# Two attention stages run as one program, with the second stage's opening placed inside the first stage's last batch

## The chip, the cores and the metric

The kernel runs on one core of one Trainium2 chip. The metric is the device time of one execution in microseconds (us); before the change the median of 3 runs is 3936.12 us (3927.42 to 3939.21). Engines are named as in the profile: PE is TensorE's matmul queue and PEld its weight loads, DVE is VectorE, ACT is ScalarE, POOL is GpSimd, and SP is the SyncE queue, which issues every DMA of this kernel.

## The reference

The layer works on x of 16 batches x 512 rows x 256 channels, with 16 heads of 16 channels, in two stages. Everything is fp32.

```python
# cross stage: keys and values come from a context of 1601 rows
x = x + tanh(g_xattn) * attention(layernorm(x), ctx)        # Wq, Wk, Wv, Wo and biases
# expert stage: self attention over 512 rows; each of its four weights depends on the batch
pooled = layernorm(x).mean(rows);  logits = relu(pooled @ gw1.T + gb1) @ gw2.T + gb2
top_vals, top_idx = top_k(logits, 2);  gates = softmax(top_vals)
proj(x) = x @ Wm.T + sum_k gates[k] * ((x @ V[idx_k].T) * S[idx_k]) @ U[idx_k].T + b
x = x + tanh(g_ffn) * proj_o(attention(proj_q(x), proj_k(x), proj_v(x)))
```

The expert stage of batch 0 reads only rows that the cross stage of batch 0 has written. Nothing in it needs the cross stage of batch 15.

## The kernel before

`flamingo_layer` calls `run_stage` twice, for the cross stage and then for the expert stage. Each call allocates its own SBUF tensors, eight PSUM banks (`bank0` to `bank6` and `heads`) and semaphores, and opens an `nc.Block()` of its own, so that all five engines meet at a barrier between the stages. The DRAM tensor `after_cross` carries the rows from one stage to the other.

Inside a stage, `ORDER` is a hand-written list of words for one batch, one word for one operation; every engine walks through the same list and does its part of each operation. The words are: `x` ("max", one 128x512 tile of scores in two banks on PE at L694, reduced to row maxima on DVE at L1009), `r` ("MS", DVE splits the maxima of a group of heads into three bf16 parts, L1046 to L1054), `M` (PE transposes them, ACT copies them into the stacked queries `qst`), `s` ("S", scores again, transposed and with the maximum subtracted, PE L755, exponential on ACT L875), `p` ("PV", probabilities times values into `heads`, PE L818), `h` ("HC", ACT copies `heads`), `o`, `a`, `O` (transposes and output projection, PE L704, L773, L713; DVE L1015, L1017, L1022), `q`, `k`, `v` (projections of the next batch, L783, L794, L723), `X`, `t` (transposes and statistics of the batch after next), and in the expert stage `H`, `l`, `g`, `c` (the choice of experts: fifteen small dependent DVE operations with one POOL operation among them, then `coef`) and `w` ("W", the batch's own weights: PE L735, DVE L1035). Four groups of heads make a batch; `kst` and `qst` hold the stacked bf16 parts of keys and queries, which go to DRAM (`write_parts`) and come back by DMA (`fill`). PE hands a bank over with `tile_full` or `ring_full`, the reader frees it with `tile_done` or `ring_free`; all engines run strictly in their own order, so one operation that waits holds everything behind it.

A stage begins with `opening` and `prologue`, which do the first batches' normalisation, weights, projections, parts and first maxima with nothing else to overlap, loops over the batches, and ends with `tail`. In the last batch the words with a batch in the future drop out, so that only S, PV, maxima and output work is left.

Of the kernel before, what the change touches and what calls it, by code (L numbers as in the profile page):

```python
# [32 lines left out]
F32 = mybir.dt.float32  # L33
# [6 lines left out]
KEYS = 1601  # L40
# [48 lines left out]
}  # L89
EARLY = {True: 8, False: 2}  # L90
# [3 lines left out]
class Uses:  # L94


    def __init__(self, plans, members):
        self.loc, self.total = {}, {}
# [47 lines left out]
class Stage:  # L146


    def __init__(self, cross):
# [11 lines left out]

        self.by_dve, self.by_pool = ([-1, 0, 2], [1, 3]) if cross else ([-1, 0], [])
# [22 lines left out]
        self.place({op: banks for op, _, banks in here})  # L185
# [70 lines left out]
    def place(self, steady):  # L256
# [3 lines left out]
        self.banks, self.freed = {}, {}  # L260
        held, entered = [None] * BANKS, None
        turn = 0
        for kind, ops in self.plans.items():
# [3 lines left out]
            for op in ops:  # L267
                users = [uses for uses in (self.tiles, self.jobs) if op in uses.loc[kind]]
# [6 lines left out]
                else:  # L275
                    where[op] = steady[op]
                freed[op] = [held[k] for k in where[op]]
                for i, k in enumerate(where[op]):
                    held[k] = (users[0], users[0].loc[kind][op] + i)
            self.banks[kind], self.freed[kind] = where, freed  # L280
            held = [h and (h[0], h[1] - h[0].total[kind]) for h in held]
            if kind == "first":
                entered = list(held)

    def batch_of(self, b, op, where):

        if isinstance(where, str):
            if where == "tail":
                return b
# [4 lines left out]
def run_stage(nc, st, sems, x_in, x_out, ctxT, w, stacks, tag):  # L294
# [7 lines left out]
    ctx = ExitStack()  # L302
    with ctx:
# [3 lines left out]
        def sem(name):  # L307
            return sems.enter_context(nc.semaphore(f"{tag}_{name}"))


        psum = [ctx.enter_context(nc.psum_tensor(f"{tag}_bank{i}", [128, 512], F32)) for i in range(BANKS)]
        heads = ctx.enter_context(nc.psum_tensor(f"{tag}_heads", [128, 512], F32))

        xt = sb("xt", [128, QT, C])
        xT = sb("xT", [128, CC, T])
        xres = sb("xres", [128, QT, C])
        xo = sb("xo", [128, QT, C])
        qf = sb("qf", [128, CC, T])
        kf = [sb(f"kf{i}", [128, CC, 512]) for i in range(2)]
        rest = sb("rest", [128, CC, 512])  # L320

        parts = [sb(f"parts{i}", [128, 3, CC, 512], BF16) for i in range(2)]
        kst = sb("kst", [128, G, 2, 2, st.keys], BF16)
        qst = sb("qst", [128, G, 2, 2, T], BF16)
        vs = sb("vs", [128, NK, C])
# [1008 lines left out]
```

## Time and profile before

| | |
|---|---|
| median of 3 runs | 3936.12 us |
| time of the profiled execution | 3933.76 us |
| its span | 3932.0 us |
| PE / DVE / ACT / POOL busy | 95% / 82% / 71% / 27% |
| one steady batch of the cross stage | 167.0 us |
| one steady batch of the expert stage | 65.7 us |
| last PE work of the cross stage | 2781.4 us |
| first S of the expert stage's batch 0 | 2866.5 us |

The profile lists for each engine how long it was busy, and the trace every instruction with its start, its duration and what ended the idle time before it. "PEclk" is the share of full clock that TensorE was granted.

### The profile page before, as it was taken

What the parts mean: (1) busy time and instruction counts of PE and PEld (TensorE: products, weight loads), DVE (VectorE), ACT (ScalarE), POOL (GpSimd) and SP (SyncE); (2) the same over time, 40 slices, a digit from 0 to 9 for tenths busy, and PEclk for the clock granted to TensorE, in tenths of its full rate; (3) what the DMA queues carried; (4) which work ended last, traced back from release to release, by engine and by line L of the source; (5) the groups of instructions that cost most, each with busy time, mean ns of one, the idle gap of its engine ahead of it and who ended that gap; (6) DMA issues with size and microseconds to landing.
All of it is one profiled execution on the core that took longest, in us unless ns stands there. A gap on an engine that the chain in (4) does not pass through costs nothing. (4 is left out here: it accounts for less than half of the span.)

```text
span 3932.0 us, 93385 instructions
## 1 busy us (share of the span) xinstructions
PE 3743.8 (95%) x27456; PEld 1415.5 (36%) x27456; DVE 3223.8 (82%) x6133; ACT 2799.0 (71%) x5155; POOL 1049.6 (27%) x1427
## 2 busy tenths in 40 slices
PE   5999999999999999999999999998489999999998
PEld 2333333333333333333333333332234444444443
DVE  7888888888888888888888887885288888888885
ACT  1777777777777777777777776777257777777776
POOL 4312213121231312213122131200234343434340
PEclk7999999999999999999999999999689999999999
DMA  6343333433434334233433334310233333333331
GB/s 175 97 108 88 97 95 101 110 96 94 101 89 112 101 100 101 83 96 104 110 87 98 93 101 97 99 45 12 83 104 126 114 125 115 124 116 124 116 117 50
DMA packets 279889, 393.48 MB, mean 100 GB/s; under 512 B 50146, under 2 KB 201954, under 8 KB 279522
## 3 DMA queue, kind: packets, MB, share of 16 engines
q1 hardware_dynamic: 279522, 388.78, 36.0%
q8 instruction: 206, 3.38, 0.4%
q14 instruction: 161, 1.32, 0.1%
HBM read 217.72 MB, written 170.97 MB: 99 GB/s over the span
## 5 line engine op out<-in xcount | busy, mean ns | idle before, releaser
L1009 DVE TENSOR_REDUCE cross_mxp<-cross_bank 128x1 f32<-128x512 f32 (+1 forms) x3328 | 2002.8, 664 | 351.9 <-PE cross_bank L694 337.5
L875 ACT ACTIVATE cross_prob<-cross_bank 128x512 f32<-128x512 f32 (+1 forms) x3328 | 1727.4, 603 | 528.2 <-PE cross_bank L755 506.8
L755 PE MATMUL cross_bank<-cross_qst,cross_kst 64*128 64x512 bf16 (+1 forms) x6656 | 911.8, 380 | 10.7 <-ACT cross_prob L875 8.1
L818 PE MATMUL cross_heads<-cross_prob,cross_vp 128*32 128x512 f32 x6656 | 867.1, 605 | 0.6 <-ACT cross_prob L875 0.3
L1009 DVE TENSOR_REDUCE expert_mxp<-expert_bank 128x1 f32<-128x512 f32 x1024 | 634.8, 683 | 83.9 <-PE expert_bank L694 76.8
L694 PE MATMUL cross_bank<-cross_kst,cross_qst 64*128 64x512 bf16 (+1 forms) x4096 | 615.6, 338 | 60.8 <-DVE cross_mxp L1009 41.0
L875 ACT ACTIVATE expert_prob<-expert_bank 128x512 f32<-128x512 f32 x1024 | 528.0, 611 | 169.4 <-PE expert_bank L755 166.4
L1179 POOL COPY cross_vp<-cross_vs 128x208 f32<-128x208 f32 x256 | 82.2, 368 | 1640.4 <-DVE cross_vs L1027 1041.5
L694 PEld LDWEIGHTS cross_bank<-cross_kst,cross_qst 64*128 64x128 bf16 x4096 | 176.4, 94 | 798.1 <-DVE cross_mxp L1009 499.5
L755 PEld LDWEIGHTS cross_bank<-cross_qst,cross_kst 64*128 64x128 bf16 (+1 forms) x6656 | 292.7, 96 | 465.7 <-DVE cross_mxp L1009 166.9
L755 PE MATMUL expert_bank<-expert_qst,expert_kst 64*128 64x512 bf16 (+1 forms) x2048 | 280.4, 381 | 12.5 <-DVE expert_mxp L1009 5.0
L818 PE MATMUL expert_heads<-expert_prob,expert_vp 128*32 128x512 f32 x2048 | 262.1, 607 | 3.1 <-issue 3.1
L818 PEld LDWEIGHTS cross_heads<-cross_prob,cross_vp 128*32 128x32 f32 x6656 | 143.2, 108 | 302.4 <-issue 190.6
L723 PE MATMUL cross_bank<-cross_wv,cross_cT 128*128 128x256 f32 (+1 forms) x832 | 208.1, 393 | 0.0
L794 PE MATMUL cross_bank<-cross_cT,cross_wk 128*128 128x512 f32 (+1 forms) x512 | 204.3, 528 | 0.5
L694 PE MATMUL expert_bank<-expert_kst,expert_qst 64*128 64x512 bf16 x1024 | 174.7, 388 | 9.6 <-DVE expert_mxp L1009 3.3
L723 PEld LDWEIGHTS cross_bank<-cross_wv,cross_cT 128*128 128x128 f32 (+1 forms) x832 | 147.4, 187 | 50.2 <-issue 15.4
L478 POOL CAST cross_parts<-cross_kf 128x1024 bf16<-128x1024 f32 (+1 forms) x60 | 51.3, 855 | 337.6 <-ACT cross_kf L911 337.3
L755 PEld LDWEIGHTS expert_bank<-expert_qst,expert_kst 64*128 64x128 bf16 (+1 forms) x2048 | 81.5, 94 | 161.2 <-ACT expert_prob L875 54.5
L487 POOL TENSOR_TENSOR cross_parts<-cross_rest,cross_parts 128x1024 bf16<-128x1024 f32 (+1 forms) x75 | 134.4, 1792 | 13.5 <-POOL cross_parts L484 13.5
L911 ACT ACTIVATE cross_kf<-cross_bank,cross_bk 128x512 f32<-128x512 f32 (+1 forms) x128 | 74.2, 594 | 67.8 <-PE cross_bank L794 62.4
L694 PEld LDWEIGHTS expert_bank<-expert_kst,expert_qst 64*128 64x128 bf16 x1024 | 44.7, 94 | 204.9 <-DVE expert_mxp L1009 105.1
(174 smaller groups left out, 3175.7 us busy)
## 6 DMA issues: line engine op xcount, KB each, us to landing
cross_k<-cross_parts SPq DMA_DIRECT2D x276, 256.0 KB
cross_kst<-cross_k SPq DMA_DIRECT2D x126, 400.2 KB, 6.5
cross_cT<-in_ctxT SPq DMA_DIRECT2D x16, 1601.0 KB, 8.6
cross_kst<-cross_k SPq DMA_DIRECT2D x128, 200.1 KB, 7.4
cross_q<-cross_parts SPq DMA_DIRECT2D x96, 256.0 KB
expert_q<-expert_parts SPq DMA_DIRECT2D x96, 256.0 KB
expert_k<-expert_parts SPq DMA_DIRECT2D x96, 256.0 KB
cross_qst<-cross_q SPq DMA_DIRECT2D x128, 128.0 KB, 3.9
```

What stands on the lines that cost most here:

```text
L478: eng.tensor_copy(out[:, 0], src).then_inc(split, 1)
L487: eng.tensor_tensor(out[:, 2], r, out[:, 1], ALU.subtract).then_inc(split, 1)
L694: mm = pe.matmul(psum[banks[e]][:, i * CW[c]:(i + 1) * CW[c]], qst[r:r + 64, g, hp, 0, 128 * qt:128 * qt + 128], kst[r:r + 64, g, hp, 0, 5 ...
L723: mm = pe.matmul(slot[0:KR[kt], 256 * i:256 * i + 256], cT[:, c, 128 * kt:128 * kt + KR[kt]], wT["v"][:, c, :], start=(c == 0), stop=(c == ...
L755: mm = pe.matmul(psum[banks[e]][0:KR[kt], :], kst[r, g, hp, half, 128 * kt:128 * kt + KR[kt]], qst[r, g, hp, half, :], start=(half == 0), ...
L794: mm = pe.matmul(out, wT["k"][:, c, 128 * m:128 * m + 128], cT[:, c, 512 * k:512 * k + CW[k]], start=(c == 0), stop=(c == CC - 1))
L818: mm = pe.matmul(heads[32 * j:32 * j + 32, :], vp[g % 2][0:KR[kt], kt, VW * j:VW * j + 32], prob[s % NPROB][0:KR[kt], hp, e, :], start=(kt ...
L875: act.activation(prob[s % NPROB][0:KR[kt], hp, e, :], psum[banks[e]][0:KR[kt], :], ACT.Exp)\
L911: done = act.activation(kf[c % 2][:, m, 0:CW[c]], src, ACT.Identity, bias=bk[:, m:m + 1])
L1009: dve.tensor_reduce(out, seen, AX.X, ALU.max).then_inc(ring_free, 1)
L1179: last = pool.tensor_copy(vp[g % 2][:, :, VW * j:VW * j + D], vs[:, :, D * (J * g + j):D * (J * g + j + 1)])
```

## The change

Both stages become one program with one block and one set of buffers. `stage_parts` (formerly `run_stage`) returns the pieces of each engine's program, and `flamingo_layer` strings them together. A table, `MEET`, says after which PV of the last cross batch which operations of the expert opening and prologue stand; all of them find a place in the last batch (and its tail). `place_all` gives the operations of that stretch the least recently used PSUM banks. The expert stage uses the cross stage's tensors: its main weights and `u` lie in the context's tensor `cT`, `v` and the scaled `u` in the columns of `kst` from 512 on, whose rows are now 1602 wide. Constants that both stages share are made once. The expert's ten small loads (biases, gate, gating weights) are issued at the very start, behind the first context.

```diff
+MEET = """
+    2 t
+    10 X X H
+    11 l
+    14 g
+    15 c
+    20 w w
...
+    25 q
+    26 k
...
+    47 x
+    49 r M
+    51 x x
+"""
...
+def meeting(cross, expert):
+    coming = [("opening", op) for op in [("stats",)] + expert.plans["opening"]]
+    coming += [("prologue", op) for op in expert.plans["prologue"]]
+    after = {int(line.split()[0]): line.split()[1:] for line in MEET.strip().splitlines()}
+    mine = [(kind, op) for kind in ("last", "tail") for op in cross.plans[kind]]
...
+        if op[0] == "PV" and (kind == "tail" or cross.turn[op] == 0):
+            for word in after.pop(op[1], []):
+                kind2, op2 = coming.pop(0)
...
-            cT = xT
-            wall = sb("wall", [128, 4, CC, C])
...
+            flat = shared["cT"][:].rearrange("p c k -> p (c k)")
+            wm = flat[:, 0:4 * CC * C].rearrange("p (n c o) -> p n c o", n=4, c=CC)
...
+            uc = [kst[:, 0, i // 2, i % 2, T:T + 2 * C].bitcast(F32) for i in range(4)]
...
+            "kst": sb("kst", [128, G, 2, 2, KEYS + 1], BF16),
...
+        @block.sync
+        def _(sp):
...
+            start()
+            small_weights()
+            run()
+            first_input()
+            main_weights()
+            last_batch()
+            second_input()
+            low_rank_weights()
+            first_parts()
+            rows_before_last()
+            cross_residual()
+            first_stacks()
+            cross_last()
+            sp.wait_ge(cross.signals["stored"], 16 * B)
+            run_experts()
...
+        @block.scalar
+        def _(act):
...
+            start()
+            start_experts()
+            constants()
+            prologue()
+            run()
+            for st, where, b, op in met:
+                if st is expert and op == ("Q", 0):
+                    constants_experts()
+                (one if st is cross else expert_one)(where, b, op)
+            run_experts()
+            tail()
...
+        @block.gpsimd
+        def _(pool):
...
+            run()
+            pack(1)
+            layernorm(0)
+            cross_residual()
+            gate_exponential(0)
+            pack(2)
+            scale_u(0)
+            pack(3)
+            layernorm(1)
+            cross_last()
+            gate_exponential(1)
+            pack_experts()
+            scale_u(1)
+            run_experts()
```

At three places the order of an engine's rows is shown, first as it was and then as it is; in the changed kernel shared tensors have lost their stage's prefix. The first is DVE in the last cross batch, during the maxima of its last group, before:

```order
L1009 TENSOR_REDUCE cross_mxp<-cross_bank 128x1 x22
L1015 RECIPROCAL cross_rden<-cross_bank 128x16
L1017 TENSOR_TENSOR cross_attn<-cross_bank,cross_rden 128x4x64
L1009 TENSOR_REDUCE cross_mxp<-cross_bank 128x1 x2
L1009 TENSOR_REDUCE cross_mxp<-cross_bank 128x4 x2
L1009 TENSOR_REDUCE cross_mxp<-cross_bank 128x1 x24
L1022 TENSOR_TENSOR cross_xo<-cross_xres,cross_bank 128x512
```

The same place of DVE now (L1181 is the reduction, L1207 a W, L546 to L555 the split of Q or K into parts):

```order
L1207 TENSOR_TENSOR expert_wall_o<-cT,bank 128x512
L1181 TENSOR_REDUCE cross_mxp<-bank 128x4 x2
L1181 TENSOR_REDUCE cross_mxp<-bank 128x1 x4
L546 CAST parts<-qf 128x1024
L549 TENSOR_TENSOR rest<-qf,parts 128x1024
L552 CAST parts<-rest 128x1024
L555 TENSOR_TENSOR parts<-rest,parts 128x1024
L1181 TENSOR_REDUCE cross_mxp<-bank 128x1 x10
L546 CAST parts<-kf 128x1024
L549 TENSOR_TENSOR rest<-kf,parts 128x1024
L552 CAST parts<-rest 128x1024
L555 TENSOR_TENSOR parts<-rest,parts 128x1024
```

The four W and the two splits, which stood alone in the expert's prologue, stand among the reductions. The second place is PE at the end of the cross stage, before:

```order
L755 MATMUL cross_bank<-cross_qst,cross_kst 65x512 x4
L818 MATMUL cross_heads<-cross_prob,cross_vp 32x512 x8
L704 MATMUL cross_bank<-cross_ident,cross_hsb 128x128 x4
L773 MATMUL cross_bank<-cross_ident,cross_attn 128x128 x8
L713 MATMUL cross_bank<-cross_wo,cross_attnT 128x256 x8
L303 UNCONDITIONAL_BRANCH
L668 UNCONDITIONAL_BRANCH
L773 MATMUL expert_bank<-expert_ident,expert_xt 128x128 x8
L799 MATMUL expert_bank<-expert_pooled,expert_gw 64x1 x2
L730 MATMUL expert_bank<-expert_gw,expert_hid 1x8
```

The same place of PE now (L825 is a maxima tile, L888 an S, L953 a PV, L897 the M of group 0, L868 a W):

```order
L953 MATMUL heads<-prob,vp 32x512 x4
L897 MATMUL bank<-identb,mparts 128x128 x8
L888 MATMUL bank<-qst,kst 65x512 x4
L953 MATMUL heads<-prob,vp 32x512 x8
L825 MATMUL bank<-kst,qst 128x512 x4
L835 MATMUL bank<-ident,hsb 128x128 x4
L906 MATMUL bank<-ident,attn 128x128 x8
L844 MATMUL bank<-wo,attnT 128x256 x8
L825 MATMUL bank<-kst,qst 128x512 x4
L888 MATMUL bank<-qst,kst 128x512 x4
L868 MATMUL bank<-kst 128x256 x4
```

The output projection of batch 15 is followed at once by the maxima and the first S of the expert's batch 0. The third place is ACT at the start of the program, before:

```order
L855 ACT_TABLE_LOAD
L855 ACTIVATE cross_gate<-cross_gate 128x1
L900 ACTIVATE cross_xT<-cross_bank 128x512 x2
L906 ACTIVATE cross_qf<-cross_bank,cross_bq 128x512 x2
L911 ACTIVATE cross_kf<-cross_bank,cross_bk 128x512 x6
```

ACT at the start now:

```order
L998 ACT_TABLE_LOAD
L998 ACTIVATE cross_gate<-cross_gate 128x1
L998 ACTIVATE expert_gate<-expert_gate 128x1
L1051 ACTIVATE xT<-bank 128x512 x2
L1057 ACTIVATE qf<-bank,cross_bq 128x512 x2
L1062 ACTIVATE kf<-bank,cross_bk 128x512 x6
```

The tanh of the expert's gate, which waits for all ten small loads, now stands ahead of the first copy of the transposed input.

## Rows read from the trace of the kernel before

**Rows 1.** The page, part 1: busy us, share and instructions.

```profile
PE 3743.8 (95%) x27456; PEld 1415.5 (36%) x27456; DVE 3223.8 (82%) x6133; ACT 2799.0 (71%) x5155; POOL 1049.6 (27%) x1427
```

**Rows 2.** Windows of a steady cross batch: stretch, length; busy PE, PEld, DVE, ACT, POOL; clock, DMA.

```profile
2087.26:2127.01 39.75, 39.73 (x288) 12.70 (x284) 33.16 (x59) 30.41 (x57) 12.89 (x18) 1.00 0.44 124
2127.01:2165.65 38.64, 37.14 (x290) 11.52 (x288) 35.09 (x59) 29.35 (x55) 12.62 (x11) 1.00 0.27 77
2165.65:2209.91 44.26, 44.19 (x346) 16.96 (x340) 36.68 (x71) 34.22 (x67) 12.79 (x19) 1.00 0.52 116
2209.91:2254.25 44.34, 44.34 (x354) 18.49 (x352) 36.79 (x66) 32.19 (x61) 0.00 (x0) 1.00 0.30 78
```

**Rows 3.** Windows of the last cross batch, up to its last PV.

```profile
2596.26:2636.12 39.86, 35.08 (x270) 10.39 (x264) 32.78 (x59) 27.71 (x53) 5.30 (x12) 0.91 0.18 42
2636.12:2676.22 40.10, 36.18 (x278) 10.75 (x276) 33.04 (x60) 27.28 (x52) 1.29 (x4) 0.87 0.01 2
2676.22:2718.33 42.11, 37.82 (x318) 12.38 (x312) 33.72 (x61) 32.96 (x63) 1.29 (x4) 1.00 0.00 1
2718.33:2771.20 52.87, 45.02 (x344) 11.97 (x340) 3.10 (x10) 42.03 (x81) 2.77 (x4) 0.97 0.06 21
```

**Rows 4.** Timeline, PE from the cross stage's end: start, duration, what, idle before.

```profile
2775.02 6.41 PE L713 MATMUL cross_bank<-cross_wo,cross_attnT 128*128 128x256 f32 x16 [0.78 <-ACT cross_attnT L898]
...
2799.24 1.94 PE L773 MATMUL expert_bank<-expert_ident,expert_xt 128*128 128x128 f32 x8 [17.81 <-DVE expert_sv L978]
...
2866.48 1.06 PE L755 MATMUL expert_bank<-expert_qst,expert_kst 64*128 64x512 bf16 x4
```

**Rows 5.** Timeline, DVE in the expert's opening.

```profile
2788.76 1.41 DVE L954 BATCH_NORM_STATS2 expert_stats<-expert_xt 128x6 f32<-128x256 f32 x4 [2.22 <-DMA expert_xt<-after_cross]
...
2803.29 0.15 DVE L1032 TENSOR_TENSOR expert_lg<-expert_gb,expert_bank 1x8 f32<-1x8 f32 x1 [4.15 <-PE expert_bank L730]
...
2807.28 0.22 DVE L1092 TENSOR_SCALAR expert_gates<-expert_gates,expert_top 1x8 f32<-1x8 f32 x1
```

**Rows 6.** Window of the expert's opening and first projections.

```profile
2796.00:2832.40 36.40, 19.83 (x64) 13.49 (x64) 14.83 (x35) 4.76 (x11) 5.46 (x7) 0.69 0.14 45
```

**Rows 7.** Timeline, PE operations of the expert stage at full clock.

```profile
2825.91 3.62 PE L723 MATMUL expert_bank<-expert_wall,expert_xT 128*128 128x256 f32 x16
...
2928.58 0.60 PE L694 MATMUL expert_bank<-expert_kst,expert_qst 64*128 64x512 bf16 x4
...
2937.80 1.99 PE L735 MATMUL expert_bank<-expert_uc,expert_vw 128*128 128x256 f32 x8
...
2940.97 1.88 PE L783 MATMUL expert_bank<-expert_xT,expert_wall 128*128 128x512 f32 x4
```

**Rows 8.** Timeline: two PV of the last batch; last split and first expert maximum.

```profile
2706.82 1.92 PE L818 MATMUL cross_heads<-cross_prob,cross_vp 128*32 128x512 f32 x16
...
2746.79 1.07 PE L818 MATMUL cross_heads<-cross_prob,cross_vp 128*32 128x512 f32 x8
...
2831.12 1.23 DVE L487 TENSOR_TENSOR expert_parts<-expert_rest,expert_parts 128x1024 bf16<-128x1024 f32 x1
...
2850.30 2.02 PE L694 MATMUL expert_bank<-expert_kst,expert_qst 64*128 64x512 bf16 x8 [1.31 <-DMA expert_kst<-expert_k]
```

**Rows 9.** Timeline, SP: the first of the expert's ten small loads.

```profile
2788.78 1.16 SPq L507 DMA_DIRECT2D expert_sv<-in_e_s  x1
```

**Rows 10.** The chain of work that ended last: landing of the last small load.

```profile
2794.97 3.04 DMA expert_gb<-in_e_gb
```

**Rows 11.** Timeline, start of the program: context load, first copy of ACT.

```profile
5.65 0.43 SPq L509 DMA_DIRECT2D cross_cT<-in_ctxT  x1
...
13.01 0.60 ACT L900 ACTIVATE cross_xT<-cross_bank 128x512 f32<-128x512 f32 x1 [3.05 <-PE cross_bank L773]
```

**Rows 12.** Groups by form: S of the cross stage; mean ns of one.

```profile
L755 PE MATMUL cross_bank<-cross_qst,cross_kst 64*128 64x512 bf16 x3072 | 589.8, 380 | 10.7 <-ACT cross_prob L875 8.1 <-DVE cross_mxp L1009 1.7 <-ACT cross_qst L896 0.5
L755 PE MATMUL cross_bank<-cross_qst,cross_kst 35*128 35x512 bf16 x3072 | 587.7, 379 | 0.0
```

More of the change, by code:

```diff
@@ L184, in __init__ @@
         self.jobs = Uses(self.plans, ("max", "OT", "O", "V", "lg", "W"))
-        self.place({op: banks for op, _, banks in here})
+        self.steady = {op: banks for op, _, banks in here}
+        self.banks, self.freed = {}, {}
     def first_maxima(self, v, opening):
@@ L254, in order, with users, place @@
         return out
[L256 to L263, printed above, removed]
+    def users(self, kind, op):
+        return [uses for uses in (self.tiles, self.jobs) if op in uses.loc[kind]]
+    def place(self, held, kinds, turn):
+        entered = None
+        for kind in kinds:
             where, freed = {}, {}
@@ new lines, in place_all @@
+def place_all(cross, expert, met):
+    held = cross.place([None] * BANKS, ("opening", "prologue", "first", "mid", "nearly"), 0)
+    held = [h and (h[0], h[1] + h[0].base(B - 1), True) for h in held]
+    age = {k: k for k in range(BANKS)}
+    now = BANKS
+    for st, where, _, op in met:
+        kind = kind_of(where)
+        users = st.users(kind, op)
+        if not users:
+            continue
+        n = 2 if op[0] in ("max", "S") else 1
+        banks = sorted(age, key=age.get)[:n]
+        st.banks.setdefault(kind, {})[op] = banks
+        st.freed.setdefault(kind, {})[op] = [held[k] for k in banks]
+        for i, k in enumerate(banks):
+            held[k] = (users[0], users[0].at(where, op) + i, True)
+            now += 1
+            age[k] = now
+    held = [h if h[0] not in (expert.tiles, expert.jobs) else (h[0], h[1] - h[0].base(0), False) for h in held]
+    expert.place(held, ("first", "mid", "nearly", "last", "tail"), 0)
@@ L435, in over_batches @@
             body(B - 2)
-            body(B - 1)
+            if not cross:
+                body(B - 1)
         def flags(b):
@@ L890, in tile_use @@
                             act.wait_ge(split_first, 4 * len(st.by_pool))
+                    elif not cross:
+                        act.wait_ge(earlier["split"], prior.splits_before(B))
                 act.wait_ge(tile_full, tiles.at(where, op) + 1)
+                if kind == "aT" and starts(b):
+                    act.wait_ge(earlier["ring_full"], prior.jobs.at("tail", ("O", 1)) + 1)
                 if kind == "M":
```

551 lines of the change are left out of this document (357 added, 194 removed).

## The prediction

> **What bounds the kernel now.** I read the page first: PE is busy 95% of the span, DVE 82%, ACT 71% [rows 1], an average over stretches that differ. Then I cut the span into windows. The bounds of those of the cross stage are the moments at which DVE starts a MS, the splitting of a group's maxima; four of them make a batch. A steady batch takes 39.75 + 38.64 + 44.26 + 44.34 = 167.0 us, with PE busy all but 1.6 of them [rows 2]. The last cross batch is different: PE is busy 35.1 of 39.9, 36.2 of 40.1, 37.8 of 42.1 and 45.0 of 52.9 us, although it has no projections of a next batch to do [rows 3]. There PE, DVE and ACT wait in turn for each other through seven banks.
>
> The timeline shows what follows. The last output projection starts on PE at 2775.02 and takes 6.41 us, to 2781.43; the first S of the expert stage starts at 2866.48 [rows 4]. These 85.05 us hold the barrier, the expert's loads, its choice of experts, weights, projections, the way of the parts through DRAM, and the first maxima, one after the other: a chain of latencies in which PE works little and at the lower clock. Eight transposes take 1.94 us there [rows 4].
>
> **What the change removes.** The whole chain between the last O and the first S leaves that place. What stays between them are two maxima tiles, which stand right ahead of the S; four tile halves take 0.60 us on PE [rows 7], so with the hand-over I leave 1 us. Gain: 85.05 - 1 = 84.0 us. The wait of the cross tail itself (heads copied, transposed, normalised, transposed) stays as it is.
>
> **What it adds to the last cross batch.** On PE, at full clock: four W, of which two take 1.99 us, so 4.0; Q and K, four matmuls each 1.88, so 3.8 and 3.8; V 3.6 [rows 7]; two sets of transposes, 1.94 at the lower clock [rows 4], so about 1 each; the tiny products of the choice of experts, about 0.7 for each of two batches; eight maxima tiles at 0.30, 2.4 [rows 7], and one M, about 0.6. Of the sum of 22 us, 13.3 fall into the first three windows, which DVE fills with maxima, and 9 into the fourth, where only S and PV are left.
>
> On DVE, whose work does not depend on PE's clock: the window from the first constants to the last split has 14.83 us of it [rows 6], the statistics add about 1.8 (1.41 and the aggregation) [rows 5], and the choice of experts is a chain that holds DVE from 2803.29 to 2807.50 [rows 5], by my estimate 1.6 us more than its instructions take. That is 18.2 us of occupied DVE in the first three windows. The eight maxima, the second choice and V fall into the fourth, where DVE is busy 3.1 of 52.9 us [rows 3]; they are covered by S and PV.
>
> **What this costs.** Two readings of the first three windows. In PE's terms: the same three windows of a steady batch have 12.0 us more PE work (121.1 against 109.1) and 5.4 us more DVE work (104.9 against 99.5) and take 122.65 instead of 122.07 us [rows 2, 3]. So PE work fits into the holes, nearly free, up to the amount added here. In DVE's terms it doesn't fit: 99.5 + 18.2 = 117.7 us. At the best share of DVE in any of these windows (35.09 of 38.64, 0.91) they need 129.6 us, 7.5 more; at the mean share of a steady batch (0.855) 137.6, 15.6 more [rows 2]. I take the middle, 12 us. What waits there is concrete: during the choice of experts and during each split (four operations that stand together) DVE frees no bank for 4 us, PE runs out of banks after two or three tiles, and ACT runs dry behind it.
>
> The fourth window: 45.0 + 9 us of PE work, less 0.6 that lies in the tail's wait, is 53.4. If PE fills it, it costs 0.6 us; at its present share of 0.85 it costs 10 [rows 3]. I take 5.
>
> A rule bears on these two terms. The Trainium skill (Perfetto Trace Analysis, Identifying the Most-Contended Engine) says that the matmul busy time is a poor measure of how near TensorE is to its limit, because its instructions are pipelined. Rows 2 and 3 agree: 12 us of "busy" come and go for 0.6 us. If the busy row were believed, the whole 22 us would be charged and the sum below would end 5 us later.
>
> **The new waits and their cover.** Expert maxima need the stacks in SBUF. Before, from the end of the last split (2832.35) to the first maximum (2850.30) it took 18 us [rows 8]. Now K's second tile stands behind the double PV at 2706.82, and the first maximum behind the PV at 2746.79 [rows 8]: 39 us, without the inserted work, against about 7 for K's copy and split plus 18. So 14 us of cover. SP's queue holds the write of the parts, the output rows of batch 14, the residual load and then the stacks, in that order; all but the last are free long before. DVE's wait for the main and low-rank weights has some 8 us of cover, estimated from the places of these operations in the list of the batch. If one of these covers is gone, PE stands at that place for the difference.
>
> **The start of the program.** ACT now does the expert gate's tanh, which waits for all ten small loads, before it copies the first transposed input. SP issues them behind the context load, from 6.08 on. In the gap the first was issued at 2788.78, the last had been issued at 2794.97 and landed 3.04 us later [rows 9, 10], 9.2 us in all: 15.3 here, and with the tanh 15.5 instead of 13.01 [rows 11], 2.5 us late. Q, its split, the parts and the first maxima all hang on that copy, so I charge 2.5 on the path. Bounds: 1, if the way of the parts at the start has slack that I do not see, and 6, if every issue takes the 1.16 us of the first.
>
> **The loops** stay as they are. The rows of `kst` are 1602 wide instead of 1601, so its second half starts at an even element; S tiles from the first half and from the odd second half take 380 and 379 ns now [rows 12], so the parity costs nothing and I charge nothing.
>
> **The sum.** 84.0 - 12 - 5 - 2.5 = 64.5 us less. The profiled execution took 3933.8 us, which is 2.4 below the median of the three runs and within their spread; 3933.8 - 64.5 = 3869 us.
>
> **Rivals.**
> Hidden: the holes of the last batch take nearly all of it, as they took the 12 us of PE. At DVE's best share and with PE filling the fourth window the charges are 7.5 + 0.6 + 1 and the time 3859; with a little more it reaches 3854. For it: the three windows of rows 3 have 22 us of idle DVE. Against it: DVE would have to be denser than in any steady window, with blocks of 4 us in the way.
>
> Exposed: a block of DVE work is not overlapped, since PE can't run ahead further than its banks, and a block of PE work (W, Q, K) isn't either, since it gives DVE no tile. If all of it is serial, the charge is 18.2 + 13.3 in the first three windows and 9 in the fourth: 40.5 instead of 17, and the time 3892. Half of that way is 3881. For it: the last batch already waits in turn. Against it: rows 2.
>
> A late operation: the cover of the stacks or of the weights is missing, and PE stands. If DVE reaches K's split 20 us late, 6 us are lost; a whole chain uncovered (18 us) gives 3887. It reaches 3900 only with a second wait of that size.
>
> Slower: the merged layout makes each cross batch slower, for instance because the two operands of S and maxima now lie elsewhere and its loads or DMAs collide. The whole gain of 64.5 us is gone when each of the 6656 matmuls of S takes 9.7 ns more than its 379 to 380, or each batch 4 us more. Rows 12 give no sign of a dependence on the place. It decides only above that price. 3946 or more.
>
> No effect: an in-order queue holds the expert's opening back until the cross stage is done, so that the gap reappears. I found no such wait in the order; 3925 to 3936.
>
> **How the numbers follow.** Forecast, charges of 10 to 27 us: 3859 to 3876 around 3869, chance 0.54. Hidden, below that: 0.15. Exposed or partly so, 3876 to 3892: 0.20. A late operation, 3887 to 3915: 0.06. Slower: 0.03. No effect: 0.02. The range for 8 in 10 takes in most of the hidden and of the exposed case: 3853 to 3889. Faster by over 0.3% (12 us, about what a measurement of this kernel can tell from no change) is all but the last two: 0.95; within 0.3%: 0.02; slower: 0.03.
>
> **What would show it.** From the last O of the cross stage to the first S of the expert's batch 0: about 1 us instead of 85. The three windows between the MS of the last batch: 134 us together instead of 122, with DVE busy 116 of them, and PE idle just behind the choice of experts and behind each split. The fourth: 58 instead of 53. PE's granted clock should not drop at the seam as it did. The first copy of ACT at 15.5 us instead of 13.0, the first maxima as much later. A steady cross batch of 167.0 and an expert batch of the same length as before. The prediction is wrong if the last batch grows by over 30 us, if an expert maximum waits for a DMA, or if a steady batch changes.

## The result and the profile after the change

The changed kernel takes 3892.69 us (median of four, 3889.76 to 3895.44) against 3932.85 us (3927.42 to 3939.21) of the kernel before, run on the same chip: ratio 0.99, 95% interval 0.9888 to 0.9913. The direction was forecast, the size was not: 3869 was predicted, and the time lies above the range that ended at 3889. The profiled execution took 3889.76 us, its span is 3888.0 us, 44.0 less than the span before. The page's first part (busy us, share, instructions), which answers to [rows 1]:

```profile
PE 3732.4 (96%) x27456; PEld 1405.8 (36%) x27456; DVE 3225.4 (83%) x6128; ACT 2796.5 (72%) x5155; POOL 1040.6 (27%) x1416
```

The work is that of before and the shares hardly move; the change has to be read in its stretches.

The gap between the stages is gone as forecast. The timeline of PE at the seam (start, duration, what, idle before), which answers to [rows 4]:

```profile
2818.25 1.12 PE L835 MATMUL bank<-ident,hsb 128*128 128x128 f32 x4
2821.26 1.94 PE L906 MATMUL bank<-ident,attn 128*128 128x128 f32 x8 [1.89 <-DVE attn L1189]
2823.97 5.82 PE L844 MATMUL bank<-wo,attnT 128*128 128x256 f32 x16 [0.78 <-ACT attnT L1049]
2829.73 0.39 PE L825 MATMUL bank<-kst,qst 64*128 64x512 bf16 x2
2830.68 0.39 PE L825 MATMUL bank<-kst,qst 64*128 64x512 bf16 x2 [0.56 <-DVE xo L1194]
2830.91 0.60 PE L888 MATMUL bank<-qst,kst 64*128 64x512 bf16 x4
```

The last output projection ends at 2829.79 and the first S starts at 2830.91: 1.12 us for the 85.05 of before. What the last cross batch pays is in its windows, cut as before at the moments at which DVE starts a MS (stretch, length; busy PE, PEld, DVE, ACT, POOL; clock, DMA), which answer to [rows 3]; the fourth row here ends at the expert's first MS, and the fifth starts with it and ends at the last PV, as the last of [rows 3] does:

```profile
2600.50:2641.48 40.98, 34.65 (x272) 10.04 (x268) 34.36 (x67) 28.31 (x53) 7.36 (x17) 0.96 0.36 92
2641.48:2689.64 48.16, 39.04 (x294) 11.42 (x292) 38.27 (x83) 28.79 (x56) 7.15 (x12) 0.89 0.07 23
2689.64:2757.24 67.60, 55.13 (x350) 18.65 (x344) 44.40 (x72) 35.78 (x67) 1.28 (x4) 0.90 0.14 47
2757.24:2807.99 50.75, 47.19 (x352) 15.91 (x350) 19.86 (x55) 38.45 (x76) 11.37 (x20) 0.97 0.25 68
2757.24:2817.36 60.12, 53.81 (x402) 17.56 (x400) 20.85 (x60) 45.55 (x88) 11.37 (x20) 0.95 0.21 58
```

The first three take 156.7 us instead of 122.1: 1.1 more in the first, 8.1 in the second, 25.5 in the third. DVE is busy 117.0 us in them, one more than the 116 forecast; the work was sized right, and what stands around it was not.

The 44.0 us, term by term: the seam -83.9; the three windows +34.7; from the last of these MS to the end of the last output projection 72.55 instead of 63.10 us, +9.45; the start and all before the last batch's first MS +4.2 (2600.50 against 2596.26); the expert stage from its first S to the end -8.4 (1057.1 against 1065.5). The last one nobody had forecast. It comes in small pieces: a steady expert batch takes 65.4 instead of 65.7 us, about 3 us in all; the last batch, from its first MS to the end, takes 76.8 instead of 81.0, most of it in the very last output projection, 3.69 instead of 6.58 us; and about 1 us lies in the first two batches. The part of the last batch comes and goes: the variants below, none of which touches it, take 76.9 to 82.3 us there.

How DVE and PE stand in each other's way in the third window is seen in two timelines. DVE, from the splitting of Q to that of K:

```profile
2725.01 0.69 DVE L546 CAST parts<-qf 128x1024 bf16<-128x1024 f32 x1 [3.43 <-ACT qf L1057]
2725.85 1.23 DVE L549 TENSOR_TENSOR rest<-qf,parts 128x1024 f32<-128x1024 f32 x1 [0.15 <-DVE parts L546]
2727.23 0.69 DVE L552 CAST parts<-rest 128x1024 bf16<-128x1024 f32 x1
2728.07 1.23 DVE L555 TENSOR_TENSOR parts<-rest,parts 128x1024 bf16<-128x1024 f32 x1
2729.44 3.88 DVE L1181 TENSOR_REDUCE cross_mxp<-bank 128x1 f32<-128x512 f32 x6
2738.23 2.48 DVE L1181 TENSOR_REDUCE cross_mxp<-bank 128x1 f32<-128x512 f32 x4 [4.91 <-PE bank L825]
2743.24 0.69 DVE L546 CAST parts<-kf 128x1024 bf16<-128x1024 f32 x1 [2.53 <-ACT kf L1062]
```

PE in the same stretch:

```profile
2721.61 1.98 PE L916 MATMUL bank<-xT,wq 128*128 128x512 f32 x4
...
2730.28 1.04 PE L888 MATMUL bank<-qst,kst 64*128 64x512 bf16 x4 [5.71 <-DVE cross_mxp L1181]
...
2734.81 2.62 PE L927 MATMUL bank<-xT,wk 128*128 128x512 f32 x4
...
2740.19 1.98 PE L927 MATMUL bank<-xT,wk 128*128 128x512 f32 x4
...
2748.50 1.04 PE L888 MATMUL bank<-qst,kst 64*128 64x512 bf16 x4 [4.36 <-DVE cross_mxp L1181]
```

The split is an instruction of DVE's in-order program right behind Q. So DVE first stands 3.43 us until ACT has copied Q, then splits for 4.29 us, and all that time it frees no bank: PE stands 5.71 us. Then PE does K, which gives DVE no tile, and DVE stands 4.91 us. At K the same again. PE comes back from each stop at its lower level, 1.2 GHz (clock 0.50; 1.00 before the first):

```profile
2718.00:2724.00 6.00, 6.00 (x32) 1.86 (x32) 1.29 (x2) 2.95 (x6) 1.28 (x4) 1.00 0.01 3
2730.00:2735.00 5.00, 4.65 (x19) 0.79 (x20) 3.21 (x6) 2.17 (x4) 0.00 (x0) 0.50 0.52 185
2748.00:2753.00 5.00, 4.50 (x19) 1.63 (x20) 4.24 (x8) 3.15 (x6) 0.00 (x0) 0.50 0.52 183
```

### The profile page after: what moved, and what is told of

Read it like the earlier page. It is cut to its first block, busy times and chain, and to the rows that moved or that the text cites. A ratio compares the mean times of both kernels' runs of the same rounds, so it can differ in the third digit from the quotient of the medians.

```text
span 3888.0 us, 93381 instructions
## 1 busy us (share of the span) xinstructions
PE 3732.4 (96%) x27456; PEld 1405.8 (36%) x27456; DVE 3225.4 (83%) x6128; ACT 2796.5 (72%) x5155; POOL 1040.6 (27%) x1416
## 4 chain that ended last, share of the span: by engine, by line
PE 90%; DVE 5%; ACT 2%; issue 1%; SPq 1%; DMA 1%; POOL 0%; DVEq 0%; ACTq 0%; POOLq 0%
PE heads L953 26%; PE bank L888 24%; PE bank L825 14%; PE bank L927 6%; PE bank L854 6%; PE bank L916 3%; PE bank L844 3%; DVE cross_mxp L1181 2%; PE bank L906 2%; PE bank L897 2%; PE bank L835 2%; PE bank L868 1%; ACT prob L1022 1%; DVE expert_mxp L1181 1%; DVE mparts L1220 1%
## 5 line engine op out<-in xcount | busy, mean ns | idle before, releaser
L1022 ACT ACTIVATE prob<-bank 128x512 f32<-128x512 f32 (+1 forms) x4352 | 2253.3, 607 | 716.4 <-PE bank L888 696.2
L1181 DVE TENSOR_REDUCE cross_mxp<-bank 128x1 f32<-128x512 f32 (+1 forms) x3328 | 2008.3, 664 | 354.9 <-PE bank L825 335.7
L888 PE MATMUL bank<-qst,kst 64*128 64x512 bf16 (+3 forms) x8704 | 1196.0, 380 | 33.4 <-DVE cross_mxp L1181 14.5
L953 PE MATMUL heads<-prob,vp 128*32 128x512 f32 (+1 forms) x8704 | 1132.8, 607 | 5.8 <-ACT qst L1047 2.9
L825 PE MATMUL bank<-kst,qst 64*128 64x512 bf16 (+1 forms) x5120 | 792.2, 347 | 73.8 <-DVE cross_mxp L1181 48.9
L1181 DVE TENSOR_REDUCE expert_mxp<-bank 128x1 f32<-128x512 f32 x1024 | 635.6, 683 | 97.9 <-PE bank L825 92.7
L888 PEld LDWEIGHTS bank<-qst,kst 64*128 64x128 bf16 (+3 forms) x8704 | 368.5, 95 | 631.1 <-ACT prob L1022 175.2
L825 PEld LDWEIGHTS bank<-kst,qst 64*128 64x128 bf16 x5120 | 222.0, 94 | 1003.7 <-DVE cross_mxp L1181 367.4
L953 PEld LDWEIGHTS heads<-prob,vp 128*32 128x32 f32 (+1 forms) x8704 | 189.9, 108 | 411.6 <-issue 271.9
L854 PE MATMUL bank<-wv,cT 128*128 128x256 f32 (+1 forms) x832 | 207.1, 391 | 0.0
L927 PE MATMUL bank<-cT,wk 128*128 128x512 f32 (+1 forms) x512 | 204.3, 528 | 0.5
L555 POOL TENSOR_TENSOR parts<-rest,parts 128x1024 bf16<-128x1024 f32 (+1 forms) x105 | 198.3, 1889 | 18.9 <-POOL parts L552 18.9
L1046 ACT ACTIVATE qst<-bank 32x1024 bf16<-32x1024 bf16 x128 | 129.9, 1015 | 48.2 <-PE bank L897 46.2
L546 POOL CAST parts<-kf 128x1024 bf16<-128x1024 f32 x75 | 66.8, 891 | 338.1 <-ACT kf L1062 336.6
```

The costliest lines, as they stand in the source:

```text
L555: eng.tensor_tensor(out[:, 2], r, out[:, 1], ALU.subtract).then_inc(split, 1)
L825: mm = pe.matmul(psum[banks[e]][:, i * CW[c]:(i + 1) * CW[c]], qst[r:r + 64, g, hp, 0, 128 * qt:128 * qt + 128], kst[r:r + 64, g, hp, 0, 5 ...
L854: mm = pe.matmul(slot[0:KR[kt], 256 * i:256 * i + 256], cT[:, c, 128 * kt:128 * kt + KR[kt]], wT["v"][:, c, :], start=(c == 0), stop=(c == ...
L888: mm = pe.matmul(psum[banks[e]][0:KR[kt], :], kst[r, g, hp, half, 128 * kt:128 * kt + KR[kt]], qst[r, g, hp, half, :], start=(half == 0), ...
L927: mm = pe.matmul(out, wT["k"][:, c, 128 * m:128 * m + 128], cT[:, c, 512 * k:512 * k + CW[k]], start=(c == 0), stop=(c == CC - 1))
L953: mm = pe.matmul(heads[32 * j:32 * j + 32, :], vp[g % 2][0:KR[kt], kt, VW * j:VW * j + 32], prob[s % NPROB][0:KR[kt], hp, e, :], start=(kt ...
```

## The experiments

All start from the changed kernel. The executions of one of them lie 4 to 18 us apart (the last section shows one cause), as much as most of the effects, so each is judged by the windows of its profiled execution, where an unchanged window repeats more closely: the first came out at 40.9 to 41.5 us in every kernel that keeps the changed order, the second at 48.1 to 48.3 wherever it was not touched, the third at 67.1 to 68.8. The window behind it repeats less well. Where its work was not touched it took 49.2 us at a granted clock of 1.00 (experiments 5 and 7), 50.8 at 0.97 and 51.9 at 0.93 (2 and 3). Each ratio is to runs of the kernel before made beside it. MS of the expert is written eMS.

| kernel | median us | ratio to before, 95% | second | third | last MS to eMS |
|---|---|---|---|---|---|
| changed | 3892.7 | 0.9888 to 0.9913 | 48.2 | 67.6 | 50.8 |
| 1 splits on POOL | 3884.0 | 0.9856 to 0.9896 | 48.1 | 54.2 | 50.8 |
| 2 splits narrow | 3883.6 | 0.9857 to 0.9891 | 48.3 | 60.0 | 51.9 |
| 3 PE's W, Q, K narrow | 3889.0 | 0.9861 to 0.9903 | 48.3 | 63.4 | 51.9 |
| 4 merged, not interleaved | 3924.5 | 0.9969 to 0.9992 | 36.1 | 42.0 | 128.6 |
| 5 choice dealt out | 3892.9 | 0.9886 to 0.9929 | 46.7 | 68.8 | 49.2 |
| 6 choice cut | 3889.2 | 0.9879 to 0.9925 | 42.1 | 67.1 | 50.8 |
| 7 = 1 and 3 | 3873.7 | 0.9826 to 0.9872 | 48.3 | 46.8 | 49.2 |
| 8 gate late | 3892.6 | 0.9885 to 0.9936 | 48.2 | 67.6 | 50.8 |
| 9 choice dealt out, product later | 3892.0 | 0.9874 to 0.9908 | 43.1 | 69.3 | 50.8 |
| 10 V narrow | 3899.3 (one run) | | 48.3 | 67.8 | 48.6 |
| 11 = 1, 8 and 9 | 3876.9 | 0.9835 to 0.9877 | 43.0 | 55.3 | 50.8 |

**1. The splits on POOL.** DVE's `start_one` splits for the cross stage alone, and POOL does the expert's two behind the packing of V for the last group:

```diff
-                if piece in st.by_dve:
+                if cross and piece in st.by_dve:
...
             pack(3)
+            split(-1)
+            split(0)
             layernorm(1)
```

> The two splits (Q and K parts) of expert batch 0 are made by POOL instead of DVE; nothing else is changed. In the changed kernel's third window of the last cross batch (from the maxima splitting of group 2 to that of group 3, 67.6 us against 42.1 before) DVE holds these two blocks for 8.2 us and stands 5.9 us in front of them for ACT's copies of Q and K. Theory 1 (DVE's blocks and the waits ahead of them starve PE of banks): the window falls by 10 to 14 us, to about 55, the fourth grows by 0 to 2, and the time is 3879 to 3884. Rival (PE's own added work, 12.6 us of W, Q and K in this window, stands serially with the maxima, because it gives DVE no tile): DVE's freed time turns into more waiting for PE, the window falls by at most 4, time 3888 to 3893. Second rival (POOL's slower split, 6.3 us against 4.1 in the same trace's steady batches, makes the stacks late): the first expert maximum waits for a DMA, and the fourth window grows by more than 3 us.

The third window:

```profile
2700.14:2754.35 54.21, 50.67 (x350) 17.60 (x344) 36.63 (x64) 35.54 (x67) 13.93 (x12) 1.00 0.15 46
```

PE's timeline around Q and K:

```profile
2732.11 1.98 PE L916 MATMUL bank<-xT,wq 128*128 128x512 f32 x4
2734.03 0.61 PE L825 MATMUL bank<-kst,qst 64*128 64x512 bf16 x4
...
2736.40 0.39 PE L825 MATMUL bank<-kst,qst 64*128 64x512 bf16 x2 [0.50 <-DVE cross_mxp L1181]
...
2738.53 1.99 PE L927 MATMUL bank<-xT,wk 128*128 128x512 f32 x4
...
2743.27 1.98 PE L927 MATMUL bank<-xT,wk 128*128 128x512 f32 x4
```

13.4 us less: the two stops of PE are gone, its clock is 1.00 in the whole window, and no maximum waits for a stack: the fourth window is the same, 50.8 us at the same clock. POOL's four operations take 1.04, 2.13, 1.04 and 2.13 us, as in a steady batch. Theory 1 holds for the splits, and its rival, 4 us at most, falls. The Trainium skill (SBUF — State Buffer, "SBUF: two separate sides") says that a GpSimd operation that reads SBUF and a DVE operation with two inputs from SBUF shut each other out, each for its whole length. Beside these splits DVE runs its maxima and one addition, which all read a PSUM bank, so the rule foresees no wait, and POOL's durations show none.

**2. The splits narrow, on DVE.** The parts of the other columns are left out.

```diff
+            if starts(b):
+                src, out, r = src[:, :, 0:8], out[:, :, :, 0:8], r[:, :, 0:8]
```

> The two splits of expert batch 0 stay on DVE at their places, with their waits, but work on 8 of 512 columns (so the parts of the rest of Q and K of that batch are left out and the output is not the reference's). DVE's busy time falls by about 7.5 us, the 5.9 us in front of ACT's copies stay. Theory 1: the third window falls by 6 to 9 us, time 3881 to 3886, less than with the splits on another engine, by the 5.9 us of waits. Rival (PE's work is serial): at most 3 us, time 3888 to 3892.

The third window:

```profile
2694.71:2754.66 59.95, 52.62 (x350) 17.89 (x344) 37.94 (x72) 35.76 (x67) 1.27 (x4) 0.97 0.15 51
```

7.7 us less, within the 6 to 9 expected. Most of DVE's work of splitting is gone, but the operations are still in its queue and stand there for ACT's copies, 3.43 and 2.53 us. The 5.7 us between this window and that of the first experiment are the price of these waits and of what is left of the two blocks, 1.3 us each.

**3. W, Q and K narrow on PE.**

```diff
...
+                        n = 16 if starts(b) else 512
-                        mm = pe.matmul(bank[:, :], wT["q"][:, c, 128 * m:128 * m + 128], xT[:, c, :],
+                        mm = pe.matmul(bank[:, 0:n], wT["q"][:, c, 128 * m:128 * m + 128], xT[:, c, 0:n],
...
```

> W, Q and K of expert batch 0 are computed on PE for the first 16 columns only (so most of the weights, Q and K of that batch are left out and the output is not the reference's); all instructions, waits, copies and splits keep their places and sizes. PE's added work in the third window falls from 12.6 to about 1.5 us. Theory 1 (DVE's blocks decide, PE's work lies in their shadow): the window falls by 3 to 5 us (the waits of DVE for ACT's copies shorten with it), time 3885 to 3889. Rival (serial PE work): the window falls by 10 to 12 us, time 3878 to 3882.

The third window:

```profile
2693.93:2757.28 63.35, 50.89 (x350) 18.30 (x344) 44.22 (x72) 35.87 (x67) 1.28 (x4) 0.84 0.15 50
```

4.3 us less. That is the number of theory 1, but both numbers had been set for a cut of 11 us. The narrow matmuls still take 5.2 us where the full ones took 12.8 (W 2.30, Q 1.24 and K 1.66 instead of 4.26, 3.97 and 4.61), so 7.6 us were cut. The window cut in two at the splitting of Q shows where they went, first in the changed kernel and then here:

```profile
2689.64:2725.01 35.37, 32.59 (x230) 11.43 (x224) 22.85 (x42) 23.99 (x45) 1.28 (x4) 1.00 0.00 1
2725.01:2757.24 32.23, 22.54 (x120) 7.22 (x120) 21.55 (x31) 11.79 (x23) 0.00 (x0) 0.79 0.30 98
2693.93:2724.61 30.68, 27.91 (x230) 10.37 (x224) 22.67 (x42) 23.98 (x45) 1.28 (x4) 1.00 0.00 1
2724.61:2757.28 32.67, 22.98 (x120) 7.93 (x120) 21.55 (x31) 11.89 (x23) 0.00 (x0) 0.69 0.29 97
```

In the first part, where W and Q stand, 4.7 us of PE's work are gone and the part is 4.7 us shorter: there the rival is right. In the second part, between DVE's two blocks and behind them, 3.0 us of K's work are gone and nothing is gained; PE is as busy as before, at a granted clock of 0.69 instead of 0.79. So only K lay in the shadow of the blocks, and theory 1 met its number for a part of its reason.

**4. Merged but not interleaved.** `meeting` appends all operations of the expert's opening behind the last output projection; SP and POOL follow in that order.

```diff
-            for word in after.pop(op[1], []):
-                kind2, op2 = coming.pop(0)
...
+            after.pop(op[1], None)
+    for kind2, op2 in coming:
```

> One program and one set of buffers as in the changed kernel, and the expert's loads as early, but all operations of the expert stage's opening, projections and first maxima stand behind the last output projection of the cross stage instead of among its last batch. Both theories of the last batch expect the three windows back at 122 us and the fourth at 53. The gap between the last output projection and the first S comes back without barrier, constants and loads: of the 85 us before, some 14 lie ahead of the first statistics there, so about 70 us. The start costs 4.2 as in the changed kernel. Time 3932.85 - 15 + 4 = 3922 (3914 to 3928). A share of the 8.4 us by which the expert stage itself was shorter than before may appear here too, if it comes from the merging and not from where its first operations stand: then 3914.

Its PE timeline at the seam, where the chain of before has come back in full view:

```profile
2776.92 6.43 PE L844 MATMUL bank<-wo,attnT 128*128 128x256 f32 x16 [0.78 <-ACT attnT L1049]
2790.55 1.94 PE L906 MATMUL bank<-ident,xt 128*128 128x128 f32 x8 [7.20 <-POOL xt L1347]
...
2798.81 0.56 PE L937 MATMUL bank<-expert_gates,expert_ones 1*128 1x8 f32 x2 [4.31 <-DVE expert_gates L1264]
2804.34 6.38 PE L868 MATMUL bank<-kst 128*128 128x256 f32 x16 [4.97 <-issue]
...
2832.02 1.94 PE L906 MATMUL bank<-ident,xt 128*128 128x128 f32 x8 [10.98 <-POOL xt L1347]
```

Expected 3922, measured 3924.5. The merging alone, with the loads early and the barrier gone, gives 0.2% (interval 0.9969 to 0.9992). The gap from the last output projection to the first S is 74.7 us, where about 70 were expected. The three windows take 118.1 us together, where the 122.1 of before were expected, and the fourth, up to the last PV, 47.84:

```profile
2723.53:2771.37 47.84, 44.55 (x344) 12.12 (x340) 3.10 (x10) 41.09 (x80) 2.79 (x4) 0.96 0.10 34
```

Against this kernel, which differs from the changed one in the order alone, the inserted work costs 38.6 us in the three windows (0.9, 12.1 and 25.6) and 12.3 in the fourth, more than against the kernel before. From the last batch's first MS to the expert's second it takes 263.3 us here and 239.7 in the changed kernel: 23.6 of the 35.9 us between the two spans are gained there. The other 4.9 lie in the start and 7.4 in the expert stage, of which 4.3 are in its last batch, the part that comes and goes. The steady expert batch takes 65.4 us here too, so that small gain comes from the merged layout or program; which part of it was not tried.

**5. The choice of experts dealt out**, three steps behind each cross maximum; `choose` now gives control back after each step:

```diff
+                if st is cross and op[0] == "max":
+                    choose_on(3)
```

> The choice of experts of expert batch 0, 15 steps of which each waits for the one before (4.2 us of DVE as one block), is dealt out: three steps behind each of the next maxima tiles of the cross stage. Same work, same engine. It concerns the second window of the last cross batch (from the maxima splitting of group 1 to that of group 2), which takes 48.2 us in the changed kernel against 40.1 before. Theory 1 (a block of DVE starves PE, the work itself fits): the window falls by 4 to 6 us to 42 to 44, and the time by as much, to 3887 to 3889. Rival (what costs there are the transposes, the first layer and the small products on PE, each waiting for ACT or DVE in turn): at most 1.5 us, time 3891 to 3893.

1.4 us less in the second window: here the rival is right, for a reason that it did not name. DVE has no block any more, but now PE stands, at the product that spreads the gates:

```profile
2678.96 0.35 PE L937 MATMUL bank<-expert_gates,expert_ones 1*128 1x8 f32 x2 [3.37 <-DVE expert_gates L1280]
```

The third window took 1.2 us more, all of it behind the splitting of Q, where nothing had been changed.

**6. The choice cut** to two small steps.

```diff
+                if starts(b):
+                    done(dve.tensor_scalar(top[:], lg[:], 0.0, None, ALU.mult))
+                    done(dve.tensor_scalar(gates[:, 1, :], lg[:], 1.0, None, ALU.mult))
+                    dve.sem_inc(gate_step, 13)
+                    return
```

> The choice of experts of expert batch 0 is left out but for two small steps (the gates of that batch are then not the reference's); the products, copies and coefficients around it stay. If the block of 4.2 us on DVE is what lengthens the second window, it falls from 48.2 to 42 to 44, as with the steps dealt out; what stays over 40.1 is the price of transposes, first layer and products. Rival: it falls by at most 1.5 us.

The second window:

```profile
2643.46:2685.52 42.06, 35.91 (x294) 11.26 (x292) 35.50 (x69) 28.52 (x56) 7.12 (x12) 0.96 0.08 26
```

6.1 us less: of the 8.1 us that the second window had grown, 6.1 are the choice, a block of about 4 us. Transposes, first layer, products and coefficients together cost 2, or 6 if the 36.1 us of experiment 4 are taken as the base.

**7. Splits on POOL and PE's work narrow**, the edits of 1 and 3.

> The splits on POOL as in the first experiment, where the third window took 54.2 us against 42.1 before, and W, Q and K of expert batch 0 computed for 16 columns only, as in the third one (output not the reference's). Theory 1 in its narrow form (DVE's blocks hid PE's work, and without them PE's work shows): the window falls by 8 to 11 us, to 43 to 46, more than the 4.3 us that the same cut gave with the splits on DVE. Rival (what is left is the order in which banks come free, or DVE's four W additions and ACT's four copies): the window falls by at most 5 us, to 49 or more.

The third window:

```profile
2697.43:2744.22 46.79, 43.26 (x350) 16.22 (x344) 36.48 (x64) 35.55 (x67) 13.96 (x12) 1.00 0.16 55
```

7.4 us less than experiment 1, just short of the 8 to 11 expected, but well over the rival's 5. Here too the cut was smaller than meant: W, Q and K take 4.78 us where they took 12.20 in experiment 1. So 7.4 us of PE's work less made the window 7.4 us shorter: without DVE's blocks all of it counts in full. The two cuts give more together (20.8) than one by one (13.4 and 4.3), by about the 3 us of K. 4.7 us over the 42.1 of before remain. That is what the narrow matmuls still take, but it was not taken apart (DVE's four additions of W are 2.8 us of work).

**8. The gate late.**

```diff
             start()
-            start_experts()
             constants()
             prologue()
+            start_experts()
```

> ACT computes the tanh of the expert's gate behind the operations of the cross stage's opening instead of ahead of them; nothing else changes. The first copy of ACT should come at 13.0 instead of 16.2 to 17.1 us. Theory (that copy is on the path of the start): the first splitting of maxima at 82.5 instead of 83.5 to 84.7, the distance to the second one 42.0 instead of 43.6 to 45.5, together 2.5 to 5 us, which is near what a comparison of the times can tell. Rival (the start waits for DMAs in any case, and the extra DMAs of the weights are what delays them): first splitting unchanged within 0.5 us.

ACT's timeline at the start, in the changed kernel:

```profile
17.03 0.20 ACT L998 ACTIVATE expert_gate<-expert_gate 128x1 f32<-128x1 f32 x1 [7.07 <-DMA expert_gb<-in_e_gb]
17.14 1.07 ACT L1051 ACTIVATE xT<-bank 128x512 f32<-128x512 f32 x2
```

And here:

```profile
13.53 0.60 ACT L1051 ACTIVATE xT<-bank 128x512 f32<-128x512 f32 x1 [3.19 <-PE bank L906]
```

The copy comes 3.6 us earlier, the first MS at 82.30 us, 1.1 to 2.7 earlier than in the ten profiles with the tanh ahead. The distance to the second MS stayed at 43.8, where 42.0 was expected, and the median did not move. So the first half of the theory holds and the second doesn't; what made 42.0 of before into 43.3 to 45.5 in most runs is open.

**9. The choice dealt out and its product two PV later**: the edit of 5, and

```diff
-    14 g
-    15 c
+    16 g
+    17 c
```

> The steps of the choice dealt out as in the experiment before, and the product that spreads the gates over the partitions moved on PE from behind PV 14 to behind PV 16, with the coefficients behind PV 17 instead of 15. With the steps dealt out alone the second window only fell from 48.2 to 46.7 us; there DVE had no block any more, but PE stood 3.4 us at that product, waiting for the gates. Theory (the chain's latency is what costs, wherever it is waited for; with two PV more of distance nobody waits): second window 42.5 to 44, third within 1 us of the 67.6 of the changed kernel. Rival (the 2.9 us of DVE work of the choice costs its length in any order): the window stays at 45 or more.

The second window and the two behind it:

```profile
2648.97:2692.05 43.08, 36.48 (x294) 11.21 (x292) 36.16 (x75) 28.54 (x56) 3.45 (x8) 0.96 0.09 26
2692.05:2761.33 69.28, 55.86 (x350) 18.86 (x344) 45.64 (x79) 35.83 (x67) 4.93 (x8) 0.88 0.14 46
2761.33:2812.10 50.77, 47.19 (x352) 15.91 (x350) 19.84 (x55) 38.48 (x76) 11.38 (x20) 0.97 0.24 68
```

5.1 us less in the second window, but 1.7 more in the third, over the 1 us allowed. 1.1 of it lie ahead of the splitting of Q, where the constants and coefficients, about 1.6 us of DVE, now stand; the rest lies behind it, as in experiment 5, where they had not moved. Net 3.4 us, too little to show in the median (3892.0).

**10. V narrow on PE**, 16 of 256 columns, a single execution.

```diff
+                            n = 16 if starts(b) else 256
-                                           cT[:, c, 128 * kt:128 * kt + KR[kt]], wT["v"][:, c, :],
+                                           cT[:, c, 128 * kt:128 * kt + KR[kt]], wT["v"][:, c, 0:n],
```

> V of expert batch 0 computed on PE for 16 of 256 columns (values of that batch left out, output not the reference's). This is 3.6 us of PE work at full clock in the fourth window (50.8 us from the maxima splitting of group 3 to that of the expert's group 0), where PE is busy 47.2 us and DVE only 19.9. Theory (there PE's work is the bound, and every us of it added costs one): the window falls by 3 to 3.6 us. Rival (the window is a chain of waits between PE and ACT, and PE's work lies in it as it lay in the steady windows): it falls by less than 1.5 us.

The window from the last MS to the expert's first:

```profile
2766.73:2815.28 48.55, 45.34 (x352) 14.97 (x350) 19.85 (x56) 38.48 (x76) 11.37 (x20) 0.96 0.26 72
```

The cut took 1.85 us of PE's busy time out of the window, less than meant, since V's narrow matmuls still take 2.13 us where the full ones took 3.99. The window fell by 2.2, at a granted clock of 0.96 for 0.97. Neither bound in us was met. The exchange is about one for one, but it is that of one execution, in a window that moves by 1 to 2 us with the granted clock.

**11. All three**: splits on POOL, choice dealt out with its product later, gate late.

> Three edits together: the splits of expert batch 0 on POOL, the choice of experts dealt out among maxima with its product two PV later, and the gate's tanh behind the cross stage's opening. If they add up in the windows: second 43 to 44 instead of 48.2, third 54 to 55 instead of 67.6, start 1.2 to 2 us earlier; 13.4 + 4.5 + 1.5 = 19.4 us less than the changed kernel's 3892.7, so 3873 (3869 to 3878). If the stacks come late instead, an expert maximum waits for a DMA and the fourth window grows by what the others give.

The second and third window:

```profile
2638.55:2681.55 43.00, 36.41 (x294) 11.07 (x292) 35.91 (x76) 28.51 (x56) 3.44 (x8) 0.96 0.09 26
2681.55:2736.89 55.34, 50.85 (x350) 17.61 (x344) 37.87 (x71) 35.58 (x67) 17.63 (x16) 1.00 0.14 46
```

3876.9 us, expected 3873, within the bounds named: 17.4 us less in the two windows and the first MS at 82.54, 0.9 earlier than in the changed kernel, where 1.2 to 2 were expected. Its interval, 0.9835 to 0.9877, lies below that of the changed kernel, so this version beats both.

## Why the prediction was wrong

**The seam: right.** 84.0 us forecast, 83.9 measured, with 1.12 us left where 1 was allowed.

**The three windows: this step failed.** "I take the middle, 12 us" was 34.7. The places of DVE's cost were named in the prediction (choice and splits free no bank for 4 us, PE runs out, ACT runs dry), and DVE's work was sized right (117.0 for 116). Two things were wrong. The price of DVE's work came from dividing it by a share of DVE taken from steady windows, which have no such blocks: there POOL makes the splits. Here the blocks brought the waits ahead of them. And "PE work fits into the holes, nearly free", read from 12 us of extra PE work that cost 0.6 us in steady windows [rows 2, 3], does not hold for this work, which counted in full wherever DVE had no block (experiments 3 and 7). By the experiments the third window's 25.5 us are: 13.4 for the splits on DVE (7.7 most of their work, 5.7 the standing for ACT's copies and what is left of the blocks), 7.4 for the part of PE's W, Q and K that was cut out, once those are out of the way, and 4.7 for the remainder. The second's 8.1 are 6.1 for the choice and 2 for the rest. The fully serial rival had set these windows at 31.5 and is surpassed. Its two mechanisms, DVE's blocks and PE's, are what the experiments show. Its time, 3892, is what was measured, but in part by luck: its charges end 3.6 us short of the 44.1 in the last batch, the start cost 1.7 more than it had, and the expert stage gave back 8.4 us that it knew nothing of.

**The fourth window: too low.** 5 forecast, 58 us in all; 60.1 measured, 7.25 more than the 52.87 of [rows 3]. Up to the end of the projection it is 9.45; the tail behind the last PV, which was to stay as it is, grew by the other 2.2. PE is busy 53.8 us of the window, near the 54.0 forecast, so what was too low is the price. Against experiment 4, 9.3 us more of PE's work make the window 12.3 us longer, and experiment 10 points the same way: PE's work counts about in full here. PE's share of 0.85 was not a share of slack that new work could use. The Trainium skill (Perfetto Trace Analysis, Identifying the Most-Contended Engine) advises against judging by matmul busy time; I let it support the view that busy PE is elastic. The steady windows showed that, and K between DVE's blocks did (experiment 3), but not W and Q ahead of them, nor the fourth window: the same row means a different thing in each, and only a cut tells which.

**The start: right in kind, low in size.** The copy came at 17.1 instead of the 15.5 forecast; all before the last batch grew by 4.2 us for the 2.5 charged, within the bounds of 1 and 6. Experiment 8 shows that 1.1 to 2.7 of it hang on the tanh.

**Covers: right.** No maximum waits for a stack, no W for its weights, and even POOL's splits, 6.87 us each where DVE took 4.29, changed nothing in the fourth window. **"PE's granted clock should not drop at the seam": wrong.** The last projection took 5.82 us, near the 6.41 of before. The granted clock was 0.62 in it (0.54 before) and 0.50 between the last PV and it, where PE stands for hsb, attn and attnT of the cross tail itself. **"An expert batch of the same length": wrong** by 0.25 us a batch in our favour. **The steady cross batch: right**, 167.1. The prediction's own alarm, the last batch growing by over 30 us, is what went off.

## What to carry to other kernels

Count inserted work by blocks, not by its sum. An operation that stands in the queue of the engine that frees the buffers costs its own length plus its wait for the operand; put such a block on an engine that is idle there (13.4 us here, for a few lines). A chain that is dealt out needs its consumer moved as well, or the wait only changes its owner: 1.4 us without, 5.1 with it.

A share of busy time from stretches with another mix is no price for a stretch with blocks. In one window 7.6 us less PE work gave 4.3, all of it ahead of DVE's blocks, and when these were gone 7.4 gave 7.4. Measure what a narrow instruction still takes before you divide by what you meant to cut.

## What the runs showed beside that

In four of the twelve profiles of the changed order and its variants, 1, 7, 9 and 10, PE stands once for 5.96 to 6.23 us in cross batch 1, the first pass of the loop, with no releaser in the trace. PE's timeline there in experiment 1:

```profile
265.75 0.62 PE L888 MATMUL bank<-qst,kst 64*65 64x512 bf16 x4
272.46 1.04 PE L825 MATMUL bank<-kst,qst 64*128 64x512 bf16 x4 [6.09 <-issue]
```

Batch 1 then takes 175.5 to 175.9 us instead of 167.2 to 169.6, whatever the variant, so the medians above carry a part that comes and goes with it. Its cause was not tried.
